# A gated-scan layer with a top-2 mixture of four experts on eight cores: expert rows in blocks of 512, 256 and 128, and the output projection inside the last projection group

## What was changed

The program is rewritten. The blocks are now 13 of 512 rows, 3 of 256 and 9 of 128, in a fixed order in which a small one stands before most large ones; which expert a block takes is worked out from the counts, level by level. The first two blocks take their rows from the first 6 chunks alone, so that their tables, gathers and transposes stand before the stage's end. A block of any size streams the same 16 pieces; the ring has 14 buffers. The first expert matrix multiplies by as many columns as the block has rows; the second makes one matmul for each 128 rows. The output projection of one token tile follows each quarter step of the last group's projections, with a quarter of its operand taken from the on-chip tile and not from DRAM; its sum, the mean and the router go through VectorE as one operation of 1024 columns and three dot products (differences to the fourth expert). The norm's variance is a squaring on ScalarE, and its roots are powers on GpSimd. The router's weights are loaded in their own order, and not rewritten element by element in DRAM. The weights of six quarter groups are held, not four. The conversion of expert weights follows a list (CONV), and stores of the gated results are issued by SyncE.

```diff
--- before.py
+++ after.py
-NB = 2 * S // T + NE - 1
-R = 11
+R = 14
+LEVELS = ((2, 512), (11, 512), (3, 256), (9, 128))
...
+def block_order():
+    small = iter([(3, 0), (3, 1), (2, 0), (3, 2), (3, 3), (2, 1), (3, 4), (3, 5), (2, 2), (3, 6), (3, 7), (3, 8)])
+    seq = [(0, 0), (0, 1)]
+    for i in range(11):
+        seq += [next(small), (1, i)]
+    return seq + [next(small)]
+
+SEQ = block_order()
+NB = len(SEQ)
...
+CONV = [0, 1, 2, 2, 2, 2, 2, 1, 3, 3, 3, 3, 3, 3, 2, 1, 3, 3, 3, 3, 3, 3, 2, 1]
...
-            sp.dma_start(allow_slow_non_contiguous=True, out=swrt,
-                         in_=wr_in.rearrange("d e -> e d")).then_inc(sem["l_wrt"], 16)
...
+                if s == NCH:
+                    sp.wait_ge(sem["a_x1"], 8 * NCH)
+                    sp.dma_start(out=wraw[:].rearrange("p d e -> p (d e)"),
+                                 in_=wr_in.rearrange("d e -> (d e)")[None, :].broadcast_to([128, NE * D])
+                                 ).then_inc(sem["l_wr"], 16)
+                store_outs(s)
...
+                if t == 24:
+                    sp.wait_ge(sem["cv"], 16 * 64)
+                    sp.wait_ge(sem["v_sch"], 1)
+                    sp.wait_ge(sem["p_a"], 16 * (G3 + 7))
+                    with sp.register("e0a") as r:
+                        sp.reg_load(r, schi[0:1, COL[0]:COL[0] + 1])
+                        for e in range(NE):
+                            with sp.If_eq(r, e):
+                                load_b1(0, e)
+                                for i in range(5):
...
+            def assign_counts(v):
+                n, rows = LEVELS[v]
+                if v <= 1:
+                    op(dv.tensor_add(cntc[:], bank(5)[:, 16:20], eone[:]), "v_n")
+                if v == 0:
+                    op(dv.tensor_copy(base[:], eone[:]))
+                op(dv.tensor_sub(rem[:], cntc[:], base[:]))
+                op(dv.tensor_tensor(ktg[:], rem[:].unsqueeze(2).broadcast_to([128, NE, 8]), thr[rows][:], ALU.is_ge))
                 op(dv.reduce_sum(kb[:], ktg[:], axis=AX.X))
-                op(dv.tensor_copy(cb[:, 0:1], kb[:, 0:1]))
-                op(dv.tensor_add(cb[:, 1:2], cb[:, 0:1], kb[:, 1:2]))
-                op(dv.tensor_add(cb[:, 2:3], cb[:, 1:2], kb[:, 2:3]))
-                for k in range(NE - 1):
...
+            def ln2(t, pair):
+                x = xr[t % 4]
                 dv.wait_ge(sem["a_base"], t + 1)
                 dv.wait_ge(sem["p_o"], t + 1)
-                op(dv.tensor_add(xr[:, m, 0:512], xr[:, m, 0:512], pb[b][:, 0:512]))
-                op(dv.tensor_add(xr[:, m, 512:1024], xr[:, m, 512:1024], pb[b + 1][:, 0:512]), "v_add")
-                for h in range(2):
-                    op(dv.bn_stats(bn2[:, t % 2, h, :], xr[:, m, h * 512:(h + 1) * 512]))
-                op(dv.bn_aggr(mv2[:, t, :], bn2[:, t % 2].rearrange("p h s -> p (h s)")), "v_var")
-
...
+            for q in range(4 * NCH):
+                c, jj = q // 4, q % 4
+                if c >= 2 and jj == 0:
+                    scan(G3 + c, jj)
+                    ln2(q - 4, 3)
+                    route_masks(c - 2)
+                    continue
+                scan(G3 + c, jj)
+                if q >= 4:
+                    ln2(q - 4, 3)
+                if c >= 2 and jj == 2:
+                    route_rows(c - 2)
+                if q == 23:
+                    assign_counts(0)
...
-            def out_projection(t, s):
-                m = t % 4
-                b = 6 if m % 2 == 0 else 4
-                pe.wait_ge(sem[f"l_om{t % 3}"], 16 * (t // 3 + 1))
+                    x.then_inc(sem["p_a"], 1)
+
+            def out_projection(t, pair):
+                c, m = t // MT, t % MT
+                s = G3 + c
                 if t == 0:
                     pe.wait_ge(sem["l_wo"], 64)
-                if t >= 2:
+                pe.wait_ge(sem["v_o"], 4 * s + 4)
+                pe.wait_ge(sem[f"l_om{t % 4}"], 16 * (t // 4 + 1))
+                if t >= 1 and t <= NT - 4:
+                    pe.wait_ge(sem["v_add"], t)
+                if t > NT - 4:
                     pe.wait_ge(sem["v_add"], t - 1)
-                if m == 0 and 1 <= t // MT <= NCH - 2:
-                    pe.wait_ge(sem["v_tab"], t // MT)
-                if m == 1:
-                    pe.wait_ge(sem["a_g"], gate_value(4 * s + 2, 3))
+                if t == NT - 3:
+                    pe.wait_ge(sem["p_pos"], 6)
+                    pe.wait_ge(sem["v_tab"], 6)
                 for k in range(16):
+                    lhsT = om[t % 4][:, k, :] if k < 12 else ost[s % 2][:, m, k - 12, :]
                     for h in range(2):
-                        i = pe.matmul(pb[b + h][:, 0:512], lhsT=om[:, t % 3, k, :],
+                        x = pe.matmul(pq[pair][:, h * 512:(h + 1) * 512], lhsT=lhsT,
                                       rhs=wout[:, k, h * 512:(h + 1) * 512], start=(k == 0), stop=(k == 15))
-                i.then_inc(sem["p_o"], 1)
+                x.then_inc(sem["p_o"], 1)
...
+            for q in range(4 * NCH):
+                projections(G3 + q // 4, q % 4)
+                if q >= 8 and q % 4 == 1:
+                    positions((q - 8) // 4)
+                if q >= 4:
+                    out_projection(q - 4, 3)
...
+            transposes2(0, 0)
+            for m in range(MT):
+                out_projection(NT - 4 + m, 3 if m % 2 == 0 else 2)
...
                     for kc in range(KC):
                         col = kc * 512 + (j % 4) * 128
-                        i = pe.matmul(pb[base + j % 2][:, 0:512], lhsT=ring[:, n % R, col:col + 128],
-                                      rhs=xT[:, kc, :], start=(kc == 0), stop=(kc == KC - 1))
+                        i = pe.matmul(bank(b0 + j % 4, r), lhsT=ring[n % R][:, col:col + 128],
+                                      rhs=xT[b % 2][:, kc, 0:r], start=(kc == 0), stop=(kc == KC - 1))
                     i.then_inc(sem["p_1"], 1)
+                    if b == 0 and j == 12:
+                        positions(6)
+                    if b == 0 and j == 20:
+                        positions(7)
...
                         for jj in range(8):
                             j = 8 * g + jj
-                            if h == 0 and j >= 30:
-                                pe.wait_ge(sem["a_ge"], JF * b + j + 1)
-                            for m in range(MT):
-                                i = pe.matmul(pb[to + m][:, 0:512], lhsT=h1[:, j, m * 128:(m + 1) * 128],
-                                              rhs=ring[:, n % R, jj * 512:(jj + 1) * 512],
+                            for m in range(TILES[b]):
+                                i = pe.matmul(bank(out_bank(b, h, m)), lhsT=h1[:, j, m * 128:(m + 1) * 128],
+                                              rhs=ring[n % R][:, jj * 512:(jj + 1) * 512],
```

More of the change, by code:

```diff
@@ L187, in build_program @@
[L187 to L197, removed]
@@ L214, in conv, with small @@
[L214 to L221, removed]
+        def small(name, shape, dtype=F32):
+            return E(nc.sbuf_tensor(name, shape, dtype))
+        idb = small("idb", [128, 128], BF16)
@@ new lines, in build_program @@
+        tri = small("tri", [128, 128], BF16)
+        ones = small("ones", [128, 128], BF16)
+        b1s = small("b1s", [128, 144])
+        sc = small("sc", [128, KC])
+        brb = small("brb", [128, NE])
+        brd = small("brd", [128, 3])
+        half = small("half", [128, 12])
+        mhalf = small("mhalf", [128, 1])
+        wini = small("wini", [128, 16])
+        eoff = small("eoff", [128, 16])
+        eone = small("eone", [128, NE])
+        thr = {512: small("thr512", [128, NE, 8]), 256: small("thr256", [128, NE, 8]),
+               128: small("thr128", [128, NE, 8])}
@@ new lines, in build_program @@
+        bio = small("bio", [128, 16])
+        pcol = small("pcol", [128, 1])
+        ids = small("ids", [128, NT], I32)
+        gcar = small("gcar", [128, 5])
+        bnb = small("bnb", [128, MT, 2, 6])
+        mv = small("mv", [128, MT, 2, 2])
+        s4 = small("s4", [128, MT])
+        dd = small("dd", [128, MT])
+        tt = small("tt", [128, 12])
+        rt = small("rt", [128, 12])
+        r4 = small("r4", [128, MT])
+        g8 = small("g8", [128, 2, MT, 2])
+        ng8 = small("ng8", [128, 2, MT, 2])
@@ new lines, in build_program @@
+        m1 = small("m1", [128, NT])
+        aa = small("aa", [128, NT])
+        bb = small("bb", [128, NT])
+        smv = small("smv", [128, NT])
+        nm = small("nm", [128, NT])
+        vv = small("vv", [128, NT])
+        ve = small("ve", [128, NT])
+        r2 = small("r2", [128, NT])
+        nb2 = small("nb2", [128, NT])
+        lraw = small("lraw", [128, NT, 3])
+        lg = small("lg", [128, MT, NE])
+        mx = small("mx", [128, MT])
+        l2 = small("l2", [128, MT])
+        df = small("df", [128, MT])
@@ new lines, in build_program @@
+        th = small("th", [128, MT])
+        gt = small("gt", [128, MT, 6])
```

(256 more changed lines are left out.)

1000 lines of the change are left out of this document (444 added, 556 removed), and 3 rows, old and new, of the table SEMS.

## The computation

```python
x = x + attn(layernorm(x)); x = x + ffn(layernorm(x))       # per batch row: 4096 x 1024
# attn: xn = rmsnorm of each half of its input, scaled
K = sigmoid(xn @ Wk)                                        # Wk 1024 x 2048
u, g_in, g_out = split(xn @ Wugg, 3)                        # Wugg 1024 x 6144
u = u * sigmoid(g_in) * (1 - K)
h[t] = K[t-1] * h[t-1] + u[t]                               # a scan over the 4096 tokens
y = (h * sigmoid(g_out)) @ Wout + residual                  # Wout 2048 x 1024
# ffn: router logits x @ Wr + br over 4 experts, the best 2 by softmax, renormalized
out = sum over the 2 of weight * (gelu(x @ W1[e] + b1[e]) @ W2[e] + b2[e])   # 1024 -> 4096 -> 1024
```

## Where the time went without the edit

| | before |
|---|---|
| time, median of 3 runs | 3998.21 us (3938.69 to 4421.53) |
| span of the profiled execution, slowest core | 3943.7 us (cores 3888.2 to 3943.7) |
| TensorE matmul busy | 3362.4 us (85%) |
| VectorE, ScalarE, GpSimd busy | 1202.3, 847.4, 515.8 us |
| moved by DMA | 601.96 MB, mean 153 GB/s |
| longest chain by line | TensorE L957 27%, L935 26%, L846 16%; SyncE's queue at L245 4% |

### One profiled run, no edit

One profiled execution on the slowest core, in us unless ns is written; L12 is line 12 of the kernel. 1 busy time (PEld: TensorE's weight loads), 2 busy tenths in 40 slices (PEclk: granted clock), 3 DMA queues, 4 the chain that ended last, 5 costly groups with the idle time before them and its releaser, 6 DMA issues.

```text
span 3943.7 us, 44517 instructions; the slowest of 8 cores (3888.2 to 3943.7 us)
## 1 busy us (share of the span) xinstructions
PE 3362.4 (85%) x15730; PEld 1519.9 (39%) x15730; DVE 1202.3 (30%) x2338; ACT 847.4 (21%) x1265; POOL 515.8 (13%) x543
## 2 busy tenths in 40 slices
PE   1158869899877887279999999999999999999998
PEld 0023424344332333134444444444444444444443
DVE  3067635455476677501101110110111110110110
ACT  1024312222223332122111222111122211122111
POOL 1000110211111121211110111110111110011100
PEclk8579989999998998689999999999999999999999
DMA  9656698956966576566555666555565655455540
GB/s 73 16 102 131 115 134 120 116 95 109 135 129 139 109 147 118 143 201 208 190 191 178 204 205 202 198 186 184 184 209 198 203 185 186 167 198 178 155 148 14
DMA packets 251581, 601.96 MB, mean 153 GB/s; under 512 B 96212, under 2 KB 162004, under 8 KB 212308
## 3 DMA queue, kind: packets, MB, share of 16 engines
q1 hardware_dynamic: 79060, 406.91, 33.6%
q0 software_dynamic: 172288, 192.08, 27.9%
HBM read 617.26 MB, written 149.13 MB: 194 GB/s over the span
## 4 chain that ended last, share of the span: by engine, by line
PE 71%; DVE 12%; SPq 5%; DMA 4%; issue 3%; ACT 2%; another core or an unknown queue 1%; DVEq 1%; POOL 1%; ACTq 0%; POOLq 0%
PE pb L957 27%; PE pb L935 26%; PE pb L846 16%; SPq L245 4%; DVE junk L549 4%; DMA wa<-Wugg 3%; PE pb L864 1%; DVE bn L542 1%; PE pb L910 1%; DVE bnb L468 1%; ACT h L802 1%; DMA xl<-x_in 1%; DVE hneg L524 1%; DVE xr L539 1%
## 5 line engine op out<-in xcount | busy, mean ns | idle before, releaser
L846 PE MATMUL pb<-xnT,wa 128*128 128x512 bf16 x4096 | 961.3, 398 | 303.9 <-DMA wa<-Wugg 142.7
L935 PE MATMUL pb<-xT,ring 128*128 128x512 bf16 x4864 | 1075.5, 383 | 66.5 <-ACT h L802 47.6
L957 PE MATMUL pb<-ring,h 128*128 128x512 bf16 x4864 | 1055.9, 379 | 0.0
L802 ACT ACTIVATE h<-pb,b1c 128x512 bf16<-128x512 f32 x608 | 417.9, 687 | 1743.9 <-PE pb L935 1638.8
L846 PEld LDWEIGHTS pb<-xnT,wa 128*128 128x128 bf16 x4096 | 412.5, 102 | 842.2 <-issue 411.0
L935 PEld LDWEIGHTS pb<-xT,ring 128*128 128x128 bf16 x4864 | 477.0, 99 | 661.8 <-issue 107.3
L957 PEld LDWEIGHTS pb<-ring,h 128*128 128x128 bf16 x4864 | 475.2, 98 | 569.6
L703 DVE SCALAR_TENSOR_TENSOR acc<-pb,tabc,acc 128x512 f32<-128x512 f32 x152 | 114.1, 751 | 737.2 <-PE pb L957 716.4
L683 DVE COPY xT<-pb 128x1024 bf16<-128x1024 bf16 x76 | 52.5, 691 | 743.8 <-PE pb L910 737.1
L424 POOL DMA_INDIRECT y_out<-acc,tabc x76 | 74.7, 983 | 1562.8 <-DVE acc L703 1547.3
L694 DVE SCALAR_TENSOR_TENSOR acc<-b2b,tabc,acc 128x1024 f32<-128x1024 f32 x76 | 97.6, 1284 | 491.0 <-DMA acc<-y_out,tabc 379.7
(11 more groups left out here) (134 smaller groups left out, 1101.3 us busy)
## 6 DMA issues: line engine op xcount, KB each, us to landing
ring<-sW SPq DMA_DIRECT2D x304, 1024.0 KB
sW<-W POOLq DMA_DIRECT2D x64, 1024.0 KB
xl<-x_in SPq DMA_DIRECT2D x32, 512.0 KB, 12.2
souts<-ost POOLq DMA_DIRECT2D x32, 512.0 KB, 3.6
xr<-x_in SPq DMA_DIRECT2D x32, 512.0 KB, 5.9
om<-souts SPq DMA_DIRECT2D x32, 512.0 KB
y_out<-xr SPq DMA_DIRECT2D x32, 512.0 KB, 9.5
wa<-Wugg POOLq DMA_DIRECT2D x48, 256.0 KB, 26.8
```

The costliest lines, as they stand in the source:

```text
L802: op(ac.activation(h1[:, j, :], pb[base + j % 2][:, 0:512], AF.Gelu, bias=b1c[:, b % 2, j:j + 1]), "a_ge")
L846: i = pe.matmul(pb[q % 6][:, 0:512], lhsT=wa[:, jj, kc, w, :], rhs=xnT[:, c, kc, :], start=(kc == 0), stop=(kc == KC - 1))
L935: i = pe.matmul(pb[base + j % 2][:, 0:512], lhsT=ring[:, n % R, col:col + 128], rhs=xT[:, kc, :], start=(kc == 0), stop=(kc == KC - 1))
L957: i = pe.matmul(pb[to + m][:, 0:512], lhsT=h1[:, j, m * 128:(m + 1) * 128], rhs=ring[:, n % R, jj * 512:(jj + 1) * 512], start=(j == 0), s ...
```

## Forecast, written ahead of the run

TensorE was taken to set the end, busy 2158 of 2244 us from 1700 us on. Start 95, first three groups 745, last group 500 and blocks 2060 sum to 3400 us, range 3230 to 3560.

## On the chip

Faster: a run takes 14.1% less time than it did.

The changed program takes 3470.62 us (median of 4 runs, 3370.59 to 3623.45), the kernel before 4161.2 (median of 4 runs, the three of the table above and one more; 3938.69 to 4421.53). The ratio is 0.859, with a 95% interval of 0.829 to 0.889.

The account below looks back on a forecast made before the run.

Parts of the forecast that it names:

- Blocks: Expert blocks at the end: blocks of 512, 256 and 128 rows take 2060 us in place of 2244; rows fall 9728 to 8576.
- the 99 ns that one weight load lasts: Small expert blocks: a 128-column matmul priced at a weight load's 99 ns, 25 us for the first matrix, 39 in all.
- the 56 forecast: Expert blocks: 56 us for waits on the ring, added to 2004 us of block work to make 2060.
- The way to the other side: Blocks: if eight cores get only 180 GB/s, 520 MB take 2890 us, total 4230; chance of slower 0.04.
- Last group: Last projection group: output projection alternates with projections, next stage's first gather already there; 484 us of work, 500 in place of 700.
- Start and first three groups: Before the last group: start 95 us in place of 200 without the router-weight rewrite, first three groups 745 in place of 800.
- lose half of their idle time: First three projection groups: they keep 689 us of matmuls and lose half their idle time, 745 us in place of 800.
- The first half of the step: Start of the kernel: without the element-by-element rewrite of the router's weights, 95 us in place of 200.
- The second half: First three projection groups: idle time halves beside 689 us of matmuls, 745 us in place of 800.

## Review

### Why the prediction was right in its sum and wrong in one step

The forecast was 3400 us, about 14% less than the 3943.7 us of the profiled execution before; the measured ratio is 0.859, 14% less too, and the profiled execution after took 3421.14 us. The main cause of the gain is three removals of nearly the same weight (medians of the eight cores). Fewer rows that hold no token took 189 us off the blocks, and a run shows it. The rewrite of 16 KB by single elements was most of the 184 us gained ahead of the first output projection: taking it alone from the kernel before gained 162. And the waits of TensorE for the router, for the table and for results to be emptied made the 175 us of the last group; runs that put router and table work back show 111 of these.

**Blocks: right, for the reason given.** The forecast went from 2244 to 2060 us by fewer rows (9728 to 8576); on the same core it became 2007. With 19 blocks of 512 rows put back alone, the blocks took 2150 us (median of the cores), the kernel before 2154, the changed program 1965. TensorE's granted clock stood at 0.98 to 1.00 of the upper of its two levels, 2.4 GHz, in all these stretches, and on core 3 its busy time fell by 232 us while its idle time stayed (84 and 85 us), so the difference is work. One price was too high: for a matmul of 128 columns I took the 99 ns that one weight load lasts, 228 us for the nine small blocks. A load still lasted 101 ns on average, but the matmuls came at 65 ns of busy time (150.6 us for 2304), 83 with the waits before them, so successive loads overlapped. That is 77 us too much; the waits were 85 us in place of the 56 forecast.

**The way to the other side did not come.** The way to be wrong that I named was that eight cores together get no more than the 180 GB/s that each had in the old block stage. Core 3 moved 254 GB/s in the new one. The old rate was what the blocks asked for: with wide blocks put back it was 190.

**Last group: right in size, and in part for causes that the forecast did not name.** The forecast went from 700 to 500 us, because the output projection alternates with the projections and the first gathered rows are there in time; from the first output projection to the first block it went from 640 to 466 (median). With the first block held until the whole table was sorted, it took 517, 51 more, of which the blocks gave 14 back. With the dot products of the router done twice, about the old VectorE time per token tile, it took 526, 60 more; the lighter router was not in the forecast's reasons, so this part was luck. If the parts add, some 64 us of the 175 are left. The waits of TensorE in this stretch on core 3 name what they can be, first in the kernel before (1012 to 1705 us), then in the changed program (919 to 1412); the total, the times and the longest:

```profile
PE pb L874 <- DVE wn L578: 66.2, 8, 24.5
PE pb L910 <- DMA xg<-sxn,gidx: 63.0, 1, 63.0
PE pb L846 <- ACT ut L738: 38.8, 6, 7.7
PE pb L846 <- DVE xr L540: 19.2, 6, 5.1
PE pb L864 <- DMA om<-souts: 17.5, 2, 11.1
...
PE pq L1082 <- DVE cmx L708: 33.4, 6, 9.2
PE pq L1069 <- DMA om<-souts: 3.0, 1, 3.0
```

The wait for gathered rows is gone, the one for the router's masks halved. The 58 us in which projections waited until ScalarE or VectorE had emptied their banks are gone too; no run took the alternation, or the banks, back alone.

**Start and first three groups: the step that failed.** The forecast took 105 us off the start, and then let the three groups "lose half of their idle time", 840 us in all for what took 1000. Core 3 needed 919 us to the third quarter of the last group's first step, which it had reached at 1012 before. The first half of the step was sound, and sized too low: the second group started 197 us earlier (541 to 343 us, medians). The rewrite alone, taken from the kernel before (its router then reads other numbers), brought that start to 371 and the first output projection from 1103 to 941 us; put back into the changed program it moved the latter from 919 to 1135. The second half was wrong: the idle time behind that did not halve, it grew. The 2112 matmuls from the second group's start to that third quarter took 560 us in place of 518 (medians); on core 3 565 in place of 497, with TensorE idle 107 us in place of 29. The forecast gave no term to the new list of conversions (pieces of 1 MB of the expert weights, rewritten in DRAM as bf16 while the projections run). The kernel before made two of them in each step (one chunk of one group), 32 in the 16 steps of the second and third groups; the list puts 42 there, up to three in a step, and the projection weights of a group's last two quarters stand behind them on GpSimd's queue. GpSimd was held at its issues, once for 107 us, and TensorE stood still for 30 and 77 us. With two conversions in each step again the 2112 matmuls took 481 us, TensorE's waits for weights on core 3 fell from 115.2 to 33.5 us, and the median span from 3352 to 3298. Whether the number of conversions or their place ahead of the weights did it stays open. DMA was already 77% busy between 200 and 1000 us in the kernel before; that was a reason to price what the list adds there.

The three errors on that core against the forecast's parts (919 for 840, 493.5 for 500, 2007 for 2060), +79, -6 and -53 us, nearly cancel, and that is luck: 3400 forecast, 3419.5 of span.

The Trainium skill, "DMA: Bandwidth & Descriptors", section "Queues, rings and completion order", says that a DMA engine takes turns between the queues that have work for it, packet by packet. What the rewrite did when it was put back fits that, though no run here shows the turns themselves: the rewrite was on SyncE's queue, yet GpSimd was held 81 us at a weight load of its own queue, and the first projection started at 109 us in place of 44.

### What to carry to other kernels

Where blocks are padded, count padded rows times the price of a row first; smaller blocks pay even when each streams a full set of weights, as long as the transfer rate has room (here 180 to 254 GB/s). Look in the first slices of a profile for DMA that is busy at a low rate: a tiny transfer in single elements can hold up everything behind it. And when weights that are needed at a fixed moment share a queue with bulk transfers, place the bulk by when the weights are issued, not only by when the bulk is needed, and give a term of the forecast to what a change adds to that queue (here 42 pieces in place of 32 in 16 steps).

### What was not expected of the hardware

A transfer of 16 KB in 4096 single elements held SyncE's next issue for 168 to 194 us in the kernel before and for 210 to 255 us when it was put back into the changed program (cores 0, 3 and 6), there with a DMA share of 1.05 at 44 GB/s.

Matmuls of 128 columns with a new weight load each can follow one another much closer than one weight load lasts. On core 3 of the changed program one small block's first matrix, 256 of them between 3086 and 3103 us, at a granted clock of 1.00, shows:

```profile
L1155 PE MATMUL pq<-xT,ring 128*128 128x128 bf16 x256 | 15.1, 219 | 1.5 <-ACT h L995 1.1 <-issue 0.4
```

That is 59 ns for one. The Trainium skill, "TensorE: Matmul & The Clock Gate", section "Back-to-back issue gap", gives about 81 ns for 128 columns and about 131 for 512 in a sustained stream. The traces do not agree: 59 to 65 ns here, and 218 to 221 for 512 columns.
